# Doubled columns in the small expert steps, warm-up matmuls ahead of them, and an earlier table

## The edit

The matmuls up of a small step read their 128 columns twice, so that each has 256 (the second half of the result is not used). 24 matmuls of 256 columns are put on TensorE behind the table's last matmuls. The loads of the first 16 steps share one decision, the minimum over their flags, instead of thresholds read for each step; it is ready before the rest of the table. Clearing the table and five operations on `place_q` move from behind the first stage into it. ScalarE applies silu once to one column ahead of the steps. In the tail, DVE sums an image's results ahead of adding the previous image.

```diff
+HEAD = max(HALVES, SLOTS)
+        warm = sb("warm", [P, 1])
-        table = sb("table", [1, 5, P + 2 * SLOTS], I32)
+        table = sb("table", [1, 3, P + 2 * SLOTS], I32)
+        head_ok = sb("head_ok", [1, 1])
+        head = sb("head", [1, 2], I32)
...
 # SyncE
-            sp.wait_ge(tbl_done, 1)
+            sp.wait_ge(head_done, 1)
+            sent_head = nc.sync.value_load(head[0:1, 0:1], min_val=SENT_HEAD, max_val=SENT_ALL)
+            pads_head = nc.sync.value_load(head[0:1, 1:2], min_val=1, max_val=PADS_ALL)
             sp.wait_ge(spare_done, 16)
...
+                if s == 0:
+                    for k in range(2):
+                        sp.wait_ge(sent_done[k], sent_head)
+                    sp.wait_ge(padat_done, pads_head)
                 if s < HALVES:
-                    for k in range(2):
-                        sp.wait_ge(sent_done[k], row[1])
-                    sp.wait_ge(padat_done, row[2])
                     landed = half_in[s]
...
-            def rows_for(g):
-                cols = [load_table(mybir.EngineType.SP, row, g) for row in ((0, 3, 4) if g * SLOTS < HALVES else (0,))]
-                return list(zip(*cols))
-
-            over_steps(sp, load_step, rows_for)
+            over_steps(sp, load_step, lambda g: load_table(mybir.EngineType.SP, 0, g))
...
 # ScalarE
             pad(act, mybir.EngineType.Activation, EXPERTS // 2)
+            a.activation(warm[:, :], eps[:, 0:1], ACT.Silu)
             act.wait_ge(tbl_done, 1)
...
 # DVE
+            def set_places():
+                v.memset(table[:, :, :], 0)
+                v.memset(upto[:, 0:1], 0.0)
+                ...  (the five operations on place_q, as they were)
...
+                if not loop and s == BATCH + 1:
+                    set_places()
...
-            v.memset(table[:, :, :], 0)
-            v.memset(upto[:, 0:1], 0.0)
-            ...  (the five operations on place_q)
...
-            v.tensor_scalar(table[:, 0, 0:P], found[0], float(P), None, ALU.mult)
-            v.tensor_scalar(table[:, 3, 0:P], found[2], float(SENT_HEAD - SENT_ALL), float(SENT_ALL), ALU.mult, ALU.add)
-            v.tensor_scalar(table[:, 4, 0:P], found[2], 1.0 - PADS_ALL, float(PADS_ALL), ALU.mult, ALU.add)
+            tlink(v.tensor_reduce(head_ok[:, :], found[2][:, 0:HEAD], axis=AX.X, op=ALU.min))
+            v.tensor_scalar(head[:, 0:1], head_ok[:, :], float(SENT_HEAD - SENT_ALL), float(SENT_ALL), ALU.mult, ALU.add)
+            v.tensor_scalar(head[:, 1:2], head_ok[:, :], 1.0 - PADS_ALL, float(PADS_ALL), ALU.mult, ALU.add)
+            v.tensor_scalar(table[:, 0, 0:P], found[0], float(P), None, ALU.mult).then_inc(head_done, 1)
             v.tensor_copy(table[:, 1, 0:P], found[1])
             v.tensor_copy(table[:, 2, LAG:LAG + P], found[1]).then_inc(tbl_done, 1)
...
-            add_late(EARLY + 1)
-            sum_results(EARLY + 2, False)
-            add_late(EARLY + 2)
-            sum_results(EARLY + 3, False)
-            add_late(EARLY + 3)
+            for b in range(EARLY + 2, BATCH):
+                sum_results(b, False)
+                add_late(b - 1)
+            add_late(BATCH - 1)
...
 # TensorE
+            for k in range(WARM):          # 24
+                t_.matmul(pair[2][:, 0, 0:PAIR], before[:, :], before[:, :].unsqueeze(1).to_broadcast([P, 2, P]),
+                          start=True, stop=True)
             pe.wait_ge(tbl_done, 1)
...
-                            ins = t_.matmul(upP[k][:, c // 2, c % 2 * PAIR:c % 2 * PAIR + n * P], wp[:, k, chunk],
-                                            xp[:, k, 0:n, :].rearrange("p h n -> p (h n)"), start=(j == 0), stop=(j == 2))
+                            ins = t_.matmul(upP[k][:, c // 2, c % 2 * PAIR:(c % 2 + 1) * PAIR], wp[:, k, chunk],
+                                            xp[:, k, 0:n, :].to_broadcast([P, 2, P]) if n == 1 else
+                                            xp[:, k, :, :].rearrange("p h n -> p (h n)"), start=(j == 0), stop=(j == 2))
```

More of the change, by code:

```diff
@@ L217, in block_kernel @@
         sent_done = sems("sent_done", 2)
-        const_set = sem("const_set")
+        const_set, place_set, head_done = sem("const_set"), sem("place_set"), sem("head_done")
         spare_done, cnt_pe, cnt_dve, tbl_step, tbl_pe, tbl_done, padat_done = [
@@ L303, in load_table @@
         def load_table(eng_type, row, g):
-            low, high = ((0, (EXPERTS * UNITS + SPARE) * P - PAIR), (0, EXPERTS - 1), (0, EXPERTS - 1), (SENT_HEAD, SENT_ALL),
-                         (1, PADS_ALL))[row]
             return nc.values_load_multi_w_load_instructions(
-                table[0:1, row, g * SLOTS:(g + 1) * SLOTS], engines=[eng_type], min_val=low, max_val=high,
-                skip_runtime_bounds_check_because="stage T made the table" if row < 3 else None)[1]
+                table[0:1, row, g * SLOTS:(g + 1) * SLOTS], engines=[eng_type], min_val=0,
+                max_val=(EXPERTS * UNITS + SPARE) * P - PAIR if row == 0 else EXPERTS - 1,
+                skip_runtime_bounds_check_because="stage T made the table")[1]
         def pad(eng, eng_type, first):
@@ L371, in load @@
                     landed = xd_in[u]
-                sp.dma_start(xd[:, u, where, :], sent[bass.ds(row[0], n * P), :].rearrange("(p h) c -> p h c", h=n)
+                sp.dma_start(xd[:, u, where, :], sent[bass.ds(row, n * P), :].rearrange("(p h) c -> p h c", h=n)
                              ).then_inc(landed, 16)
@@ L410, in _ @@
                 sp.dma_start(yre[:, :, t, :], r_main[MAIN + t * P:MAIN + (t + 1) * P, :, :]).then_inc(rest_in, 16)
-            fetch(EARLY + 1, yin_early)
-            fetch(EARLY + 2, yin_late)
-            fetch(EARLY + 3, yin_late)
+            for b in range(EARLY + 1, BATCH):
+                fetch(b, yin_early if b == EARLY + 1 else yin_late)
             for b in range(EARLY):
@@ L679, in set_up @@
                 v.tensor_tensor(bn[:, 12:14], bn[:, 6:8], par[:, 2:4], ALU.add).then_inc(dve_set, 1)
+            def set_places():
+                v.memset(table[:, :, :], 0)
+                v.memset(upto[:, 0:1], 0.0)
+                plink = chain(dve, place_set, 0, 0)
+                dve.wait_ge(const_set, 9)
+                plink(v.tensor_scalar(place_q[:, 4:5], place_q[:, 0:1], -2.0 * HALVES, None, ALU.add))
+                plink(v.scalar_tensor_tensor(place_q[:, 2:3], place_q[:, 1:2], place_q[:, 4:5], place_q[:, 0:1],
+                                             ALU.mult, ALU.add))
+                plink(v.tensor_scalar(place_q[:, 4:5], place_q[:, 0:1], -2.0 * FEWEST - HALVES, None, ALU.add))
+                plink(v.scalar_tensor_tensor(place_q[:, 3:4], place_q[:, 1:2], place_q[:, 4:5], place_q[:, 0:1],
+                                             ALU.mult, ALU.add))
+                plink(v.tensor_scalar(place_q[:, 3:4], place_q[:, 3:4], float(EXPERTS * UNITS), None, ALU.add))
             def rstd1(i, p, k):
```

## The computation

```python
x = x + _L0_conv_ref(_ln_c(x), ...)      # depthwise 3x3, BN, relu, prune, 1x1, BN, relu, prune
t = _to_tokens(x)                        # 12544 tokens of 128 channels
t = t + _L0_ffn_ref(_ln_t(t), wg, w0, w1, wo)
x = _from_tokens(t, x)

def _L0_ffn_ref(x, wg, w0, w1, wo):      # E = 16 experts, K = 2, M = 256
    top_vals, top_idx = jax.lax.top_k(x @ wg, K)
    top_w = softmax(top_vals)
    dense_w = sum(one_hot(top_idx, E) * top_w[..., None])
    for e in range(E):
        h = jax.nn.silu(x @ w0[e]) * (x @ w1[e])
        out = out + dense_w[..., e:e + 1] * (h @ wo[e])
    return out
```

## Baseline

| what | us |
| --- | --- |
| median of 3 runs | 654.22 |
| the profiled execution: its own time | 653.92 |
| its span in the profile | 652.1 |
| TensorE busy | 574.6 (88%) |
| DVE busy | 458.4 (70%) |
| GpSimd busy | 416.8 (64%) |
| ScalarE busy | 375.3 (58%) |

### One profiled run, no edit

How to read it: one execution, slowest core, us unless ns; L and a number is a source line. 1 busy time by engine, 2 the same in 40 slices (tenths; PEclk the granted TensorE clock), 3 DMA queues, 4 the chain that set the end, 5 groups by cost and what they waited for, 6 DMA issues and landing times.

```text
span 652.1 us, 12578 instructions
## 1 busy us (share of the span) xinstructions
PE 574.6 (88%) x3853; PEld 491.4 (75%) x3853; DVE 458.4 (70%) x1363; ACT 375.3 (58%) x1035; POOL 416.8 (64%) x433
## 2 busy tenths in 40 slices
PE   7999999999999985323999999999999999999933
PEld 6666666666666663213999999999999999999932
DVE  3479999999999999473333566667777777776633
ACT  2255655566666654402433687787777777777610
POOL 4006777777777777774222467777777777777750
PEclk7999999999999998755555899999999999999985
DMA  8879211111111111163211133345555555455438
GB/s 161 199 236 342 76 53 52 49 53 53 53 53 49 53 49 55 49 117 74 57 42 38 42 100 105 104 152 183 172 161 169 183 171 172 159 172 182 155 109 270
DMA packets 54420, 77.00 MB, mean 118 GB/s; under 512 B 13152, under 2 KB 38624, under 8 KB 54368
## 3 DMA queue, kind: packets, MB, share of 16 engines
q1 hardware_dynamic: 37616, 48.74, 26.4%
q0 software_dynamic: 13056, 26.97, 11.9%
q10 hardware_dynamic: 3696, 0.64, 0.8%
HBM read 39.75 MB, written 36.56 MB: 117 GB/s over the span
## 4 chain that ended last, share of the span: by engine, by line
PE 48%; POOL 14%; DVE 13%; issue 12%; ACT 8%; DMA 4%; DVEq 0%; SPq 0%; POOLq 0%; ACTq 0%
PE pair L1211 17%; POOL result L496 11%; PE pair L1219 8%; PE pair L1076 6%; PE pair L1100 4%; ACT sq L554 3%; PE pair L1085 3%; PE pair L1054 3%; DVE acc_x L745 3%; POOL sent L481 2%; PE pair L1204 2%; DMA result<-hs,acc_x 2%; ACT hs L543 2%; PE pair L1064 2%; ACT hs L538 2%
## 5 line engine op out<-in xcount | busy, mean ns | idle before, releaser
L496 POOL DMA_INDIRECT result<-hs,acc_x x212 | 216.6, 1021 | 111.9 <-issue 57.4
L481 POOL DMA_INDIRECT sent<-rows,slot x192 | 189.1, 985 | 87.5 <-issue 55.8
L1004 DVE TENSOR_TENSOR acc_x<-xpad,pair 128x512 f32<-128x512 f32 (+1 forms) x114 | 74.1, 650 | 107.1 <-ACT xpad L639 106.6
L1211 PE MATMUL pair<-xT_hi,wup_hi 128*128 128x256 f32 (+1 forms) x456 | 146.5, 321 | 0.0
L1211 PE MATMUL pair<-xT_lo,wup_hi 128*128 128x256 f32 (+1 forms) x456 | 137.6, 302 | 0.0
L1211 PE MATMUL pair<-xT_hi,wup_lo 128*128 128x256 f32 (+1 forms) x456 | 137.6, 302 | 0.0
L1219 PE MATMUL pair<-wo_sb,acc_x 128*128 x848 | 121.3, 287 | 0.6 <-DVE acc_x L1004 0.6
L1076 PE MATMUL pair<-xpad,tap_diag 128*128 128x392 f32 x320 | 111.9, 496 | 6.1 <-ACT hs L538 6.1
L1219 PEld LDWEIGHTS pair<-wo_sb,acc_x 128*128 128x128 f32 x848 | 111.0, 202 | 0.8 <-issue 0.8
L639 ACT ACTIVATE xpad<-pair 128x512 f32<-128x512 f32 (+1 forms) x114 | 64.7, 567 | 80.9 <-PE pair L1211 80.9
L1076 PEld LDWEIGHTS pair<-xpad,tap_diag 128*128 128x128 f32 x320 | 59.4, 189 | 55.3 <-DVE xpad L705 9.6
(11 more groups left out here) (202 smaller groups left out, 740.7 us busy)
## 6 DMA issues: line engine op xcount, KB each, us to landing
acc_x<-sent SPq DMA_DIRECT2D x98, 130.0 KB, 2.1
rows<-result SPq DMA_DIRECT2D x28, 384.0 KB, 4.1
xres<-in_x SPq DMA_DIRECT2D x16, 392.0 KB, 3.8
out_x<-xres SPq DMA_DIRECT2D x13, 384.0 KB
w<-in_L_ffn_w SPq DMA_DIRECT2D x2, 2048.0 KB, 13.2
result<-hs,acc_x POOLq DMA_INDIRECT x212
sent<-rows,slot POOLq DMA_INDIRECT x192, 2.3
sent<-padrow SPq DMA_DIRECT2D x1, 2080.0 KB, 14.7
```

The costliest lines, as they stand in the source:

```text
L481: g.indirect_dma_start(out=sent, out_offset=bass.IndirectOffsetOnAxis(ap=to[:, t, c:c + 1], axis=0), in_=from_[:, t, c, :], in_offset=None ...
L496: g.indirect_dma_start(out=result, out_offset=bass.IndirectOffsetOnAxis(ap=xd[:, u, h, P + 1:P + 2].bitcast(I32), axis=0), in_=yb[:, u, h, ...
L1004: v.tensor_tensor(hidden(hh[:, t % 2, :], width), hidden(sg[:, t % 2, :], width), hidden(upP[t % 2][:, 1, :], width), ALU.mult).then_inc(h ...
L1211: ins = t_.matmul(upP[k][:, c // 2, c % 2 * PAIR:c % 2 * PAIR + n * P], wp[:, k, chunk], xp[:, k, 0:n, :].rearrange("p h n -> p (h n)"), s ...
```

## On the chip

The edit saved 5.3% of the run time.

The kernel after takes 620.09 us (median of 4 runs, 617.97 to 620.72); the ratio to before is 0.9469, 95% interval 0.9444 to 0.9495. The forecast was 620.7 us, with a range from 617.0 to 626.5. The profiled execution took 617.97 us, the shortest of the four, with a span of 616.2 us against 652.1 us: 35.9 us, while the medians differ by 34.1 us.

The account below looks back on a forecast made before the run. The prediction took TensorE, at the lower clock, to set the pace in the small steps. Savings of 24 (small steps) + 2.5 (next two iterations) + 6.5 (earlier rows) + 0.5 (tail) = 33.5 us gave 620.7 us, range 617.0 to 626.5.

Parts of the forecast that it names:

- The clock follows the wider matmuls: Small steps: the clock rise follows wider matmuls, since 55 us of narrow ones never brought it; twelve should take 1.43 us.
- over before the rows land: Before the small steps: the warm-up matmuls end before the rows land; no time was set on it.
- The earlier rows: Between the table's end and the first load: the rows should come 6.5 us earlier, five from reads and 1.5 from the table.
- the ten register reads: SyncE before the first load: ten reads instead of 24 should leave 1.6 us, five less.
- the shorter way to the table: End of the table: constants moved away and a shorter end should give 1.5 us.
- The second 128 columns cost nothing: Matmuls up: twelve of 128 columns take 2.45 us, twelve of 256 take 2.40 us with the clock still mostly low.
- A small step of 1.99 us on TensorE, 2.05 us by the loop over ScalarE and DVE: Small steps after the change: TensorE needs 1.99 us each; the loop over ScalarE and DVE allows about 2.05.
- The stretch from the first transpose to the last small step's matmuls: Small steps: 55.3 us before should become 31 us, 24 us less.
- its first three iterations: Start of the small steps: 2.7 us each expected, then about fourteen of 2.05 us.
- The two slow iterations at the start of the large steps: Iterations at 358.80 and 362.64 us, slow before the change, should give 2.5 us more.
- The large steps keep their pace, so all of it arrives: Large steps: their pace stays unchanged, so the earlier savings all reach the total time.
- The tail's new order: Tail of the kernel: the new order should give 0.5 us.

## Afterwards

### Why the prediction was right, and which of its steps was not

**The cause.** The 34.1 us (654.22 to 620.09 us) are for the most part TensorE's clock in the 16 small expert steps. With neither the doubled columns nor the warm-up matmuls, but all else of the change, the kernel took 646.77 us: the two parts that act on the clock are worth 26.7 us, the rest of the change 7.4 us. In the kernel before, the granted clock was 0.50, the lower of its levels (1.2 GHz), for those steps although TensorE was busy without a gap; after, it is 1.00 (2.4 GHz), and a small step takes 1.99 us where it took 3.63.

**The clock follows the wider matmuls: half right, and the step that failed.** The prediction read from one place in the trace (the clock rose behind the first 256-column matmuls, after 55 us of 128-column ones) that width decides, and left it to the doubled columns to hold the clock; of the warm-up it said only that it would be over before the rows land. That width is needed to hold the clock is the part that failed. The runs show that rise and hold differ. From the lower level the small steps' undoubled matmuls never brought a rise, although TensorE was busy throughout, and the doubled ones did within the second step: doubled columns without the warm-up took 623.41 us. To stay at the higher level, the undoubled ones suffice here: with the warm-up and undoubled columns the kernel took 618.95 us, the clock 1.00 throughout. With the rows as early as after the change, either part alone has nearly the whole gain, so they are no sum of two gains. The forecast of the time survives, since the clock is up before the first step in the kernel after. What it is in the doubled matmuls that brings the rise stays open: no run tried a warm-up of narrow matmuls, and width alone is not shown to decide (see the last section).

The Trainium skill ("TensorE: Matmul & The Clock Gate", Part 1: The HAM clock gate) says that "the default state is throttled, and activity releases the throttle". The traces agree for the doubled columns. They do not for the undoubled ones: in the kernel before, TensorE was busy for 15.00 of 15.00 us (350 to 365 us) at a granted clock of 0.51.

**The earlier rows: 6.5 us, right in sum, and with a second role.** The first transpose comes 6.6 us earlier relative to the end of the first stage. The prediction put the ten register reads that are left of 24 on SyncE at 1.6 us, a saving of 5, and the shorter way to the table at 1.5. The first load is issued 2.01 us behind its release (6.55 us before), a saving of 4.5; the table is ready 1.7 us sooner after the first stage, and the rows take 0.35 us less from issue to transpose, so two small misses cancel. The profile's chain of the kernel after names a scatter (`sent`) as the last release of this load. But scatters into `sent` still start until 300.6 us, after the load was issued at 294.09 us, so it waited only for those of the first 14 images (`HEAD_ROUNDS`), and most likely the register reads, not this scatter, set its time. What the prediction did not see is that the earlier rows are what makes the warm-up work. The warm-up alone, put into the kernel before, took 653.64 us, a ratio of 0.9995: TensorE then idled 4.84 us for the rows and the clock fell from 1.00 to 0.50 in that pause. In the kernel after the pause is 0.27 us, and in the kernel with the warm-up and undoubled columns there is none. The doubled columns do not depend on early rows: alone in the kernel before they gave 628.16 us.

**The second 128 columns cost nothing: nearly right, but read from a mixed row.** The prediction set twelve narrow matmuls at 2.45 us beside twelve wide ones at 2.40 us, but in the kernel before the clock rose inside those wide ones:

```profile
364.00:364.50 0.50, 0.50 (x4) 0.50 (x4) 0.00 (x0) 0.00 (x0) 0.39 (x1) 0.50 0.28 87
364.50:365.00 0.50, 0.50 (x6) 0.50 (x5) 0.00 (x0) 0.00 (x0) 0.50 (x1) 0.81 0.00 0
```

Twelve doubled matmuls wholly at the lower level, those of the first small step in the two kernels with doubled columns and no warm-up, take 2.56 and 2.57 us, 0.11 us more than narrow. At the higher level it is 1.29 us narrow and 1.43 us wide, and a whole step is 0.09 us longer. The kernel with the warm-up and undoubled columns has the same time within its spread.

**A small step of 1.99 us on TensorE, 2.05 us by the loop over ScalarE and DVE.** Most steps run at 1.99 us with TensorE busy in 4.00 of 4.00 us; two take 2.25 and 2.20 us. The stretch from the first transpose to the last small step's matmuls was forecast at about 31 us and took 31.26. The prediction put 2.7 us on its first three iterations; in the trace the first two take 2.77 us and the fourteen behind them 2.02 us each. The two slow iterations at the start of the large steps gave 2.47 us of the 2.5 forecast.

**The large steps keep their pace, so all of it arrives: right.** From their first full iteration to the last scatter there are 265.18 us before (365.69 to 630.87) and 264.00 us after (331.83 to 595.83); the other six traces have 264.9 to 266.1 us.

**The tail's new order, 0.5 us.** From the last scatter to the end the three traces with the old order take 20.96 to 21.23 us, the five with the new one 20.37 to 21.16 us; the means differ by 0.4 us. The ranges overlap and the order was not run by itself, so this term is not shown.

**Silu's early table** was left out of the sum. The load of ScalarE's table moves from 305.44 us, among the first steps, to 286.20 us, where ScalarE waited anyway; it takes 1.28 us in both. What that gives in time was not measured. The Trainium skill ("ScalarE: Activation LUTs", What ACT_TABLE_LOAD costs) measures 1283 ns for the load, and the trace agrees.

### What to carry to other kernels

Look at the granted clock beside the busy share: a TensorE that is busy all the time may run at the lower level for a whole stage of small matmuls. Ask two questions of such a stage, what raises the clock and what lets it fall: a burst of wide matmuls ahead was enough for undoubled matmuls that followed without a pause and was worth nothing when they followed after 4.84 us (pauses between were not tried), so measure the pause; wider matmuls in the stage itself did not need that and cost about 0.1 us a step. Before keeping two remedies, run each alone, in the kernel before too: here they overlap almost fully, and the warm-up alone needed another part of the change, the earlier rows, to work at all.

### What the runs showed that was not expected

- At the lower clock, 128-column matmuls that filled the engine did not raise it in 55 us; at the higher clock, the same matmuls kept it for 30 us (16 small steps, with the warm-up and undoubled columns), until the large ones. The level depends on what was there before, not only on the work at hand.
- Width alone is not shown to decide the rise. In the first stage of the kernel before, twelve matmuls of only 144 columns (L1100, 0.27 us each with their weight loads) ran at the lower level, and the clock rose right behind them; in the kernel after it rose while the same twelve ran (0.70 from 267 us). Chain of waits, then windows, of the kernel before:

```profile
265.65 3.24 PE pair L1100 x12
```

```profile
267.00:268.00 1.00, 1.00 (x6) 1.00 (x6) 0.00 (x0) 0.00 (x0) 0.71 (x1) 0.50 0.20 67
268.00:269.00 1.00, 0.88 (x4) 0.53 (x3) 0.00 (x0) 0.09 (x1) 0.96 (x1) 0.50 0.20 67
269.00:270.00 1.00, 0.00 (x0) 0.00 (x0) 0.00 (x0) 1.00 (x9) 0.72 (x1) 0.94 0.20 67
```

- A pair of a 128x128 weight load and one matmul takes 0.11 us with 128 columns and 0.12 us with 256 at the higher clock (1.29 and 1.43 us for twelve); at the lower one it takes 0.20 us with 128 and 0.21 us with 256 (2.45 and 2.57 us for twelve). Halving the columns saves a tenth or less.
- Reading 24 values into registers took most of the 6.55 us between the table's end and the first load, on the path in front of the stage: in the kernel before with the doubled columns alone, the profile's chain runs through SyncE's reads (L307) from 294.69 to 300.90 us.
